# Three small groups of TensorE work moved by one position in a hand-ordered transformer step

### What is the reference?

```python
x = L0_attn_x                                   # (32, 256, 128) f32
x = x + _L0_attn_ref(_layernorm(x), ...)        # softmax(q k^T / sqrt(8)) v, no mask
x = x + _L0_ffn_ref(_layernorm(x), ...)         # losses of 8 autoencoders -> argmin -> that expert's adapter
x = x + _L1_attn_ref(_layernorm(x), ...)        # the same attention, rotary and causal
x = x + _L1_ffn_ref(_layernorm(x), ...)         # sigmoid(xr W_r) * (relu(xk W_k)^2 W_v)

# inside _L0_ffn_ref
losses = jnp.mean((recon - x[None]) ** 2, axis=(2, 3))
idx = jnp.argmin(losses, axis=0)
a = jax.nn.relu(jnp.einsum('btd,bdr->btr', x, Wa_down[idx]) + ba_down[idx][:, None, :])
adapter_out = jnp.einsum('btr,bro->bto', a, Wa_up[idx]) + ba_up[idx][:, None, :]
```

### Which lines change?

The positions at which the blocks are weighed become an explicit table, `weighed_at`. In layer 1 these are the old positions (5, 8, 11); in layer 0 block 0 moves from 6 to 5, and blocks 1 and 2 stay at 10 and 14. In layer 0 `transpose_max`, still at position 5, is issued ahead of that block, so that position 5 ends with `transpose_max`, `weigh` of block 0, `f_losses`, where before it had `f_losses`, `transpose_max`, and position 6 ended with `weigh`. `f_project_down` in layer 0 moves from position 15 to 14, where it comes behind `weigh` of block 2. The programs of the other engines are unchanged.

```diff
+        self.weighed_at = {5: 0, 8: 1, 11: 2} if causal else {5: 0, 10: 1, 14: 2}
...
     dict(F_GRAM=2, TX=1, LAST_PV=2, F_TX=3, QK=4, TMAX=5, F_LOSS=5, TOUT=7, F_UP=8, TBACK=10,
-         F_H=11, Y=12, V=13, F_DOWN=15, PV_AFTER=3, M_KR=None, M_TX=None, M_V=None,
+         F_H=11, Y=12, V=13, F_DOWN=14, M_KR=None, M_TX=None, M_V=None,
...
                     if p == at["LAST_PV"] and done:
                         weigh(done, done.layer.NK - 1)
-                    if it:
-                        for k in range(it.layer.NK - 1):
-                            if p == it.layer.block_last[k] + at["PV_AFTER"]:
-                                weigh(it, k)
+                    if S.kind() == 0 and p == at["TMAX"] and S.item(CARRY):
+                        transpose_max(S.item(CARRY), S)
+                    if it and p in it.layer.weighed_at:
+                        weigh(it, it.layer.weighed_at[p])
                     if p == at["F_TX"] and S.ffn(-3):
                         f_transpose_x(S.ffn(-3), S)
...
                     if p == at["TOUT"] and done:
                         transpose_out(done, S)
-                    if p == at["TMAX"] and S.item(CARRY):
+                    if S.kind() == 1 and p == at["TMAX"] and S.item(CARRY):
                         transpose_max(S.item(CARRY), S)
```

More of the change, by code:

```diff
@@ L163 @@
     dict(TX=0, F_DOWN=1, F_GRAM=1, F_TX=2, M_V=2, LAST_PV=2, QK=3, F_LOSS=3, V=4, TOUT=6, TMAX=7, F_UP=8, M_TX=8,
-         TBACK=10, M_KR=9, F_H=10, Y=11, PV_AFTER=3,
+         TBACK=10, M_KR=9, F_H=10, Y=11,
          M_STATS=0, STATS=1, F_STATS=1, M_CENTRE=4, F_MOMENTS=2, M_GATE=3, M_MIXED=6, F_EXPERT=4, COSINES=5,
@@ L176 @@
          M_STATS=0, M_MIXED=1, M_CENTRE=3, M_GATE=4, M_DELTA=0, M_RSTD=1, M_SQUARE=0, M_ACT=2, M_MOVE_X=4,
-         M_KR=1, M_V=2, M_TX=3, PV_AFTER=3),
+         M_KR=1, M_V=2, M_TX=3),
 )
```

### What did one profiled run look like?

How to read it: one execution, slowest core, us unless ns; L and a number is a source line. 1 busy time by engine, 2 the same in 40 slices (tenths; PEclk the granted TensorE clock), 3 DMA queues, 4 the chain that set the end, 5 groups by cost and what they waited for, 6 DMA issues and landing times. The chain is left out here.

```text
span 1180.2 us, 37303 instructions
## 1 busy us (share of the span) xinstructions
PE 1130.0 (96%) x13132; PEld 809.1 (69%) x13132; DVE 952.5 (81%) x2399; ACT 815.2 (69%) x1793; POOL 588.1 (50%) x1131
## 2 busy tenths in 40 slices
PE   3999999999999999999999998999999999999995
PEld 2466677677777777777666676777777777777664
DVE  4878888888888888888886777889889998888753
ACT  2278767777777777767766666777777777777672
POOL 4433233232333323233232666777777777777662
PEclk9999999999999999999999999999999999999998
DMA  5865443434434343443424234445454555454400
GB/s 148 215 154 143 101 109 87 114 84 104 101 86 117 89 103 94 94 108 83 115 69 115 71 97 94 111 116 122 119 122 117 128 128 124 112 126 118 98 17 18
DMA packets 113707, 126.06 MB, mean 107 GB/s; under 512 B 15697, under 2 KB 103922, under 8 KB 104306
## 3 DMA queue, kind: packets, MB, share of 16 engines
q1 hardware_dynamic: 113090, 123.41, 43.2%
q10 hardware_dynamic: 432, 0.27, 0.1%
HBM read 84.32 MB, written 37.75 MB: 103 GB/s over the span
## 5 line engine op out<-in xcount | busy, mean ns | idle before, releaser
L593 ACT ACTIVATE probs<-b 128x512 f32<-128x512 f32 x896 | 530.0, 597 | 279.3 <-PE b L1097 275.1
L783 DVE TENSOR_REDUCE negmax<-a 128x2 f32<-128x512 f32 (+1 forms) x896 | 600.8, 682 | 126.4 <-PE a L1074 118.3
L1074 PE MATMUL a<-kstack,qstack 72*128 72x256 bf16 (+1 forms) x2048 | 353.5, 265 | 12.9 <-DMA kstack<-parts_scratch 9.3
L1097 PE MATMUL b<-qstack,kstack 75*128 75x256 bf16 (+1 forms) x2048 | 344.4, 259 | 2.2 <-ACT probs L593 1.8
L1074 PEld LDWEIGHTS a<-kstack,qstack 72*128 72x128 bf16 x2048 | 174.2, 99 | 123.2 <-DVE negmax L783 49.2
L1120 PE MATMUL o<-probs,vpad 128*32 128x256 f32 (+1 forms) x4096 | 246.7, 358 | 2.1 <-POOL probs L461 2.1
L461 POOL TENSOR_SCALAR_AFFINE_SELECT probs<-probs 128x256 f32<-128x256 f32 (+1 forms) x384 | 184.4, 489 | 80.9 <-ACT probs L593 77.8
L1097 PEld LDWEIGHTS b<-qstack,kstack 75*128 75x128 bf16 x2048 | 182.2, 97 | 27.4 <-ACT probs L593 5.3
L472 POOL TENSOR_TENSOR resid<-qk,parts 128x512 f32<-128x512 f32 x64 | 76.1, 1189 | 187.8 <-ACT parts L642 187.7
L1120 PEld LDWEIGHTS o<-probs,vpad 128*32 128x32 f32 x4096 | 109.3, 109 | 81.0 <-issue 16.2
L1071 PE MATMUL a<-mask,ident_bf 128*128 128x256 bf16 (+1 forms) x384 | 119.4, 311 | 2.2 <-DMA kstack<-parts_scratch 2.2
(11 more groups left out here) (137 smaller groups left out, 1684.5 us busy)
## 6 DMA issues: line engine op xcount, KB each, us to landing
qstack<-parts_scratch SPq DMA_DIRECT2D x192, 192.0 KB
kstack<-parts_scratch SPq DMA_DIRECT2D x192, 192.0 KB
parts_scratch<-parts SPq DMA_DIRECT2D x64, 384.0 KB, 2.6
parts_scratch<-parts SPq DMA_DIRECT2D x64, 128.0 KB, 2.5
out_dram<-x_sb SPq DMA_DIRECT2D x32, 128.0 KB, 7.0
x_sb<-in_x_dram SPq DMA_DIRECT2D x7, 512.0 KB, 4.2
qstack<-maxT SPq DMA_DIRECT2D x64, 24.0 KB
w_late<-in_w_late_dram SPq DMA_DIRECT2D x2, 672.5 KB, 5.7
```

The costliest lines, as they stand in the source:

```text
L593: nc.scalar.activation(probs[:, layer.probs_at(it.n, c), :], bank_b[c % 2][:, :], ACT.Exp)\
L783: nc.vector.tensor_reduce(out=negmax[:, it.n % 2, qt, heads[0]:heads[-1] + 1], in_=bank_a[c % 2][:, :].rearrange("p (h k) -> p h k", k=key ...
L1074: mm = nc.tensor.matmul(ps[:, i * keys:(i + 1) * keys], qstack[0:KROWS, it.n, h * T + qt * P:h * T + qt * P + P], kstack[0:KROWS, it.n, h ...
L1097: mm = nc.tensor.matmul(bank_b[c % 2][:, i * nq:(i + 1) * nq], kstack[0:KROWS + MROWS, it.n, h * T + kt * P:h * T + kt * P + P], qstack[0: ...
```

### How fast was the old version?

| | |
|---|---|
| median of 3 runs | 1186.44 us (1185.82 to 1188.58) |
| profiled execution | 1181.86 us, span 1180.2 us, mean granted clock 0.994 |
| TensorE matmuls (PE) busy | 1130.0 us (96%) |
| VectorE (DVE) busy | 952.5 us (81%) |
| ScalarE (ACT) busy | 815.2 us (69%) |
| GpSimd (POOL) busy | 588.1 us (50%) |
| PE busy from 100 to 560 us, within layer 0 | 459.64 of 460 us, granted clock 1.00 |
| PE busy from 640 to 1150 us, within layer 1 | 497.85 of 510 us, granted clock 1.00 |

### Did it help?

Change in run time: +1.9%.

The changed kernel takes 1206.15 us (median of 6 runs), the kernel before 1185.66 us in the same comparison: a ratio of 1.0191, interval 1.0169 to 1.0214, or about 20 us slower. The profiled execution took 1205.6 us, with a span (first to last instruction) of 1203.9 us and a mean granted clock of 0.992.

A forecast was written before the change was run, and what follows sets the result against it. The prediction took TensorE to set the time in layer 0, with layer 1 unchanged. Plus 0.65 minus 0.25, about 0.4 us in each of 31 steps, gave 12 us: 1198 us, range 1184 to 1207.

The forecast's parts named there:

- In-order ScalarE: Layer 0, positions 6 to 7: with the weighing block gone, ScalarE's exponential and move hold the output transposes until about 1.3 us.
- The size of that wait: Layer 0, output transposes: due some 0.67 us after pair 6 starts, possible at about 1.3; stall about 0.65 us per step.
- The saving: Layer 0, TensorE: two entries into few-column matmuls fall away, at the maxima transposes and down projection; 0.2 to 0.3 us per step.
- its entry and its way back: Down projection joining block 2: entering costs about 0.1 us, returning to score pairs perhaps another 0.1 us.
- the term for what the change adds: Layer 0, TensorE: one stall of about 0.65 us per step ahead of the output transposes.
- no slack later in the step: Layer 0, TensorE: busy 459.64 of the 460 us from 100 to 560, so its stream cannot absorb the stall.

### Why was the prediction right in direction and wrong in size?

**The main cause.** The change made the kernel 20 us slower, since TensorE waits in each of 31 layer 0 steps for ScalarE's move of the row maxima before it may start the output transposes. The weighing block of 1.0 us used to lie between score pair 6 and those transposes, and it covered an exponential and the move behind it. Moved ahead of pair 6, it delays the exponential that stands in front of the move and covers nothing. The wait is 0.76 us per step: from the score pair of position 7, the output transposes started after 0.98 us instead of 0.22. With nothing but the move queued ahead of that exponential, it went away, the layer 0 step fell from 19.35 to 18.57 us (18.64 before the change) and the kernel took 1189.5 us, a ratio of 1.0016 (0.9999 to 1.0034) to the kernel before. With the transposes issued one position later instead, they started at the same 1.42 us after pair 6, 0.44 of the 0.71 us per step came back, and the kernel took 1195.6 us.

**In-order ScalarE, right.** The prediction said that the move cannot run before pair 6 is computed and its exponential done, whatever the maxima do. After the change ScalarE sat idle for 1.08 us with the maxima ready in PSUM. The Trainium skill, "TensorE: Matmul & The Clock Gate", in the table at its head, has ScalarE's queue as strictly first in, first out; this trace agrees, with those 1.08 us of idle time ahead of a move that had its data.

**The size of that wait, too small.** The prediction took 0.65 us, from an earliest start of the transposes of about 1.3 us after pair 6, which is little more than the end of the move (1.27 us). They start at 1.42 us: the move ended at 303.30 and the transposes came at 303.44, so 0.14 us more pass between the engines. The wait is 0.76 us, and 0.03 us more lie in the transposes themselves.

**A second wait, not in the sum.** The prediction put down no cost for issuing the transposes of the maxima first at position 5. They write the bank from which ScalarE is just moving the feed-forward input; that move ended at 300.38 and the transposes started at 300.47, 0.49 us behind the pair instead of 0.31. This costs 0.18 us per step. The trace of the kernel before had it: the same move ended there at 308.93, and the place freed for the transposes was at 308.86, where the losses stood:

```profile
308.71 0.22 ACT L691 ACTIVATION_READ_ACCUMULATOR f_xnT<-m 128x1 f32 x1
308.86 0.24 PE L1299 MATMUL mt<-neg_expert,f_rowloss 128*1 128x8 f32 x4
```

With the losses issued first again, on top of the change, this gap closed to 0.31 us. But the weighing block then took 1.00 us again instead of 0.88 until the next group, so the step fell by only 0.04 us and the kernel stayed at 1206.25 us.

**The saving, about right in sum, wrong in its parts.** The prediction estimated 0.2 to 0.3 us per step for joining the groups that use few columns; the traces show 0.32, of which 0.09 come from the down projection and 0.23 from position 5. The down projection was to save its entry and its way back; moved alone, it left the time unchanged (1185.1 us), with a step 0.02 us shorter. Only its entry went. The block still took 1.00 us before the projection could start, as it does before full-width scores, the projection still took 0.58 us to the next pair, and most of the 0.09 us was given back at the transposes of position 1. At position 5, the losses behind the weighing block hide 0.12 us of the block's end (0.88 instead of 1.00 us to the next group), which the prediction did not have; that the sum came out near is partly chance. The Trainium skill, "TensorEngine Tiling (Array Packing)", Key Properties, says that a change of tiling mode, not of the tile alone, drains TensorE. The trace fits it: from 32 to 64 columns the block took its full 1.00 us, as from 32 to 128, while the single-column losses behind it started after 0.88 us. No run separates the mode from other differences between these groups.

**The sum.** Predicted: 0.65 less 0.25, about 0.4 us per step, 12 us, 1198 us. Measured: 0.76 (the wait), 0.03 (the output transposes themselves), 0.18 (the second wait) and 0.06 (the transposes of position 1), less 0.32: 0.71 us per step, 22 us in 31 steps, against 20 us in the kernel's time. The step that failed is the term for what the change adds, 0.65 us against 1.03 us: the wait itself was taken 0.11 us too short, and the second wait, 0.18 us, was put at nothing. That TensorE's stream has no slack later in the step to take the wait up was right: the trace before the change shows no wait of PE between 100 and 560 us, and the step grew by the full net amount.

Open: with the wait removed, the steady step was 0.07 us shorter than before the change, but the kernel was not faster. Of the 8.7 us between the two profiled executions, 3.4 us lie in the steps that fill the pipeline and pass to layer 1, and their cause was not isolated. Another 6.5 us lie in layer 1, whose order the change leaves alone; 4.7 of them are two steps with a granted clock of 0.92 and 0.84, where the kernel before had 1.00. The profiled execution of the changed kernel has one such step too (22.00 us at 0.84, against 18.94 at 1.00 before). Why the clock fell in these executions and not in that of the kernel before, and how much of it is in the medians, is not shown.

### What carries over to other kernels?

In a hand-ordered stream a block of work is often the cover for another engine's chain. Before it is moved, look at which waits fall into its time, count from the instruction that starts that chain to the one that needs its end, with the delay between engines on top, and move the link on the other engine along with it. Moving a group that writes a shared bank earlier also needs a look at when the bank's last reader ends. A saving of a tenth of a microsecond at a switch of array shape counts only once such waits are priced.

### What did the runs show of the hardware?

Four things had not been expected. From the end of a move on ScalarE to the start of the matmuls that waited for it, 0.14 us pass (303.30 to 303.44). A score bank's round, from the start of TensorE's pair through VectorE's reduction to the next pair in the same bank, took 1.18 us where TensorE had to wait for it (315.12 to 316.30), so the third of three score positions in a row, 0.44 us each, waited 0.29 us. A group with few columns issued behind another saved its entry of 0.09 us; the end of the 32-column block was shortened, from 1.00 to 0.88 us, only by single-column matmuls behind it, not by the 64-column projection. And at an idle time of 1.45 us, or just after it, TensorE's granted clock fell to 0.50 (1.2 GHz) for 3.4 and 6.8 us in two steps of one execution, which took 1.7 and 3.0 us longer than the same steps of an execution of the kernel before, with the same idle times at 1.00.
